# Product-key lookup: part of a one-hot weighting given from VectorE to ScalarE

## The diff under test

VectorE makes the unweighted one-hot columns in the lower half of `B` and not in the upper half, multiplies them by the upper weights into the upper half, and then by the lower weights, in place, for tokens 56 to 127 only. ScalarE does the same in place for tokens 0 to 55, with one instruction of 32 columns for each token, whose scale is a column of `wlT`; it does so after the Exp and ahead of the gate. ScalarE's copy of the lower weights is split: 56 tokens are copied once each, 72 are repeated 8 times. TensorE's picks wait for both engines.

```diff
+ACT_TOKENS = 56
...
-    whT, whX, wlX = t.sb("whT", [P, P], F16), t.sb("whX", [P, P, JL], F16), t.sb("wlX", [P, P, JL], F16)
+    whT, whX, wlX = t.sb("whT", [P, P], F16), t.sb("whX", [P, P, JL], F16), t.sb("wlX", [P, P - ACT_TOKENS, JL], F16)
+    wlT = t.sb("wlT", [P, ACT_TOKENS])
...
                 if finish:
                     wait(pe, c_ab, i - 2, 1)
+                    wait(pe, c_lower, i - 2, 1)
                     pick(i - 2, 0, 2)
...
-                    nc.scalar.copy(wlX[:, :, :], ps_wl.unsqueeze(2).broadcast_to([P, P, JL])).then_inc(c_tc.sem, 1)
+                    nc.scalar.copy(wlT[:, :], ps_wl[:, 0:ACT_TOKENS])
+                    nc.scalar.copy(wlX[:, :, :], ps_wl[:, ACT_TOKENS:].unsqueeze(2).broadcast_to(
+                        [P, P - ACT_TOKENS, JL])).then_inc(c_tc.sem, 1)
...
                     nc.scalar.activation(e[:, :, :], e[:, :, :], ACT.Exp).then_inc(c_e.sem, 1)
+                if spread:
+                    wait(act, c_tc, i - 1, 1)
+                    wait(act, c_upper, i - 1, 1)
+                    for k in range(ACT_TOKENS):
+                        last = nc.scalar.activation(B[:, 1, k, :], B[:, 1, k, :], ACT.Copy, scale=wlT[:, k:k + 1])
+                    last.then_inc(c_lower.sem, 1)
                 if finish:
                     wait(act, c_o, i - 2, 1)
...
-                over_runs = lambda w: w[:, :, :].unsqueeze(2).broadcast_to([P, P, JJ // JL, JL])
-                ch.link(v.tensor_tensor(runs(0), over_runs(colX),
+                over_runs = lambda w: w[:, :, :].unsqueeze(2).broadcast_to([P, w.shape[1], JJ // JL, JL])
+                ch.link(v.tensor_tensor(runs(1), over_runs(colX),
...
-                ch.link(v.tensor_tensor(runs(1), runs(0), over_runs(wlX), ALU.mult))
-                v.tensor_tensor(runs(0), runs(0), over_runs(whX), ALU.mult)
+                ch.link(v.tensor_tensor(runs(0), runs(1), over_runs(whX), ALU.mult))
+                vec.sem_inc(c_upper.sem, 1)
+                rest = runs(1)[:, ACT_TOKENS:, :, :]
+                v.tensor_tensor(rest, rest, over_runs(wlX), ALU.mult)
```

More of the change, by code:

```diff
@@ L1397, in lookup_experts @@
     c_ab = Count(mem, "one_hots_made", 1)
+    c_upper = Count(mem, "upper_columns_made", 1)
+    c_lower = Count(mem, "lower_columns_made", 1)
     c_h = Count(mem, "down_summed", NH)
```

## The program it belongs to

```python
sim = jnp.einsum('pbnhd,hkpd->pbnhk', q, keys)
sx, ix = jax.lax.top_k(sim[0], TOPK)
sy, iy = jax.lax.top_k(sim[1], TOPK)
...
scores, pk = jax.lax.top_k(all_scores, TOPK)
indices = jnp.take_along_axis(all_indices, pk, axis=-1)
wd = table_down[indices]
wu = table_up[indices]
h = jnp.einsum('bnd,bnhkd->bnhk', xn, wd)
h = jax.nn.gelu(h, approximate=False) * jax.nn.softmax(scores, axis=-1)
out = jnp.einsum('bnhk,bnhkd->bnd', h, wu)
```

## Where the time went without the edit

| | before |
|---|---|
| time, median of 3 (lowest to highest) | 4512.21 us (4507.92 to 4512.35) |
| the profiled execution: time, span | 4514.92 us, 4513.2 us |
| TensorE matmul busy | 3879.9 us, 86% |
| VectorE busy | 3405.1 us, 75% |
| ScalarE busy | 2012.8 us, 45% |
| granted TensorE clock, mean | 0.912 |

### One profiled run, no edit

One profiled execution on the slowest core, in us unless ns is written; L12 is line 12 of the kernel. 1 busy time (PEld: TensorE's weight loads), 2 busy tenths in 40 slices (PEclk: granted clock), 3 DMA queues, 4 the chain that ended last, 5 costly groups with the idle time before them and its releaser, 6 DMA issues. The chain is left out here.

```text
span 4513.2 us, 89939 instructions
## 1 busy us (share of the span) xinstructions
PE 3879.9 (86%) x31231; PEld 2437.4 (54%) x31231; DVE 3405.1 (75%) x11060; ACT 2012.8 (45%) x2321; POOL 120.9 (3%) x142
## 2 busy tenths in 40 slices
PE   5899456999989998999899995589888898888988
PEld 4788342333333333333333334488777787777878
DVE  4122455877778787878787872999999999999995
ACT  2011121576666666666667660233433333333332
POOL 0200220000000000000000000000000000000000
PEclk8799777999999999999999996699989899898889
DMA  2588524001010101010101004000000000000000
GB/s 104 195 293 294 197 90 106 1 1 17 1 18 1 17 1 18 1 17 1 17 1 17 1 1 158 7 12 12 17 12 12 12 12 16 13 12 12 12 13 14
DMA packets 95356, 197.83 MB, mean 44 GB/s; under 512 B 16193, under 2 KB 75881, under 8 KB 81769
## 3 DMA queue, kind: packets, MB, share of 16 engines
q1 hardware_dynamic: 84448, 168.40, 12.1%
q0 software_dynamic: 4608, 12.59, 0.8%
q10 hardware_dynamic: 6048, 13.63, 0.8%
HBM read 154.74 MB, written 39.85 MB: 43 GB/s over the span
## 5 line engine op out<-in xcount | busy, mean ns | idle before, releaser
L1070 DVE TENSOR_REDUCE mxc<-sq 128x1 f32<-128x512 f32 (+2 forms) x2394 | 1441.0, 642 | 396.7 <-PE sq L1116 294.7
L999 ACT ACTIVATE pT<-st,abias_pair 128x1024 f32<-128x1024 f32 (+1 forms) x1159 | 1179.8, 1064 | 588.5 <-PE st L1131 441.4
L1116 PE MATMUL sq<-ka,qa 128*128 128x512 f16 (+2 forms) x2394 | 868.2, 373 | 98.7 <-DVE mxc L1070 33.4
L1116 PEld LDWEIGHTS sq<-ka,qa 128*128 128x128 f16 x2394 | 231.6, 97 | 932.2 <-DVE mxc L1070 814.9
L1131 PE MATMUL st<-qa,ka 128*128 128x512 f16 (+1 forms) x2318 | 680.1, 369 | 23.2 <-issue 22.9
L1151 PE MATMUL o<-pT,vpair 128*32 128x512 f32 (+1 forms) x4624 | 594.7, 584 | 0.0
L1529 PE MATMUL ps_up<-arena,G 128*128 128x256 f32 x2048 | 478.3, 397 | 25.1 <-DVE G L1703 25.1
L1488 PE MATMUL ps_down<-xh_t,arena 128*128 128x128 f32 x4096 | 471.7, 276 | 5.6 <-ACT G L1552 5.6
L1488 PEld LDWEIGHTS ps_down<-xh_t,arena 128*128 128x128 f32 x4096 | 465.6, 192 | 13.1 <-ACT G L1552 11.5
L1529 PEld LDWEIGHTS ps_up<-arena,G 128*128 128x128 f32 x2048 | 406.3, 200 | 87.6 <-DVE G L1703 28.5
L1577 ACT ACT_TABLE_LOAD x32 | 41.1, 1283 | 637.7 <-PE ps_up L1529 637.7
(11 more groups left out here) (250 smaller groups left out, 4290.2 us busy)
## 6 DMA issues: line engine op xcount, KB each, us to landing
w<-in_w SPq DMA_DIRECT2D x80, 1024.0 KB
kq<-halves SPq DMA_DIRECT2D x8, 1024.0 KB, 3.9
ka<-kq SPq DMA_DIRECT2D x54, 128.0 KB
qa<-kq SPq DMA_DIRECT2D x54, 128.0 KB
sorted_x<-blank SPq DMA_DIRECT2D x5, 1024.0 KB, 9.0
xs<-sorted_x SPq DMA_DIRECT2D x40, 128.0 KB
sorted_y<-y ACTq DMA_DIRECT2D x40, 128.0 KB, 1.7
x_rows<-in_x SPq DMA_DIRECT2D x4, 1024.0 KB, 9.8
```

Source lines behind the costliest of these rows:

```text
L999: nc.scalar.activation(pT[s % 4][:, :, q0:], st[:, s % 2, :, q0:], ACT.Exp, bias=abias[u][:, hd, kt:kt + 1]).then_inc(c_exp.sem, 1)
L1070: nc.vector.tensor_reduce(mxc[:, hd, a, k:k + 1], sq[:, n % 2, 0:w], AXX, ALU.max).then_inc(c_max.sem, 1)
L1116: last = mm(sq[:, n % 2, 0:w], m.qa[uu][hd][:, q:q + P], m.ka[uu][:, k * QB:k * QB + w], start=True, stop=(k < b))
```

## Timing with the edit

The edit cost 0.65% of the run time.

The change made the kernel slower: 4541.7 us (median of 4, 4541.5 to 4541.77) against 4510.16 us for the kernel before on the same chip, a ratio of 1.0065 with a 95% interval of 1.0052 to 1.0077. The profiled execution has a span of 4540.0 us at a mean granted clock of 0.911, which was 0.912 before.

The account below looks back on a forecast made before the run. VectorE was taken to bound the lookup; 1.0 us saved per tile less about 0.3 for the gate's delay was counted as 0.7 us, 22 us over 31 tiles, giving 4490 us, with a range of 4475 to 4511 us.

Parts of the forecast that it names:

- A gain of some 22 us: Whole lookup: 0.7 us gained per tile of 128 tokens, 22 us over 31 tiles.
- VectorE gives up 1.0 us per tile: VectorE's lower-half multiply: 2.29 us for 128 tokens becomes about 1.3 for 72; at most 32 us over 31 or 32 tiles.
- the small instructions overlap and take 0.21 us each, 12 us together: ScalarE's 56 added multiplies: neighbours overlap, estimated 0.21 us each, about 12 us, ending near 3555.0, before ScalarE is wanted.
- Without overlap: ScalarE's multiplies at 0.31 us each last 17 us, TensorE some 7 us late, near 4620 us; slower by over 0.2%: 0.13.
- the gate comes some 2.1 us late where the up products are short: ScalarE's pause there is 22.50 instead of 25.39 us, so gate, GELU and down products come some 2.1 us late.
- a delay of 2.1 us costs only 0.3 us because it has room: At VectorE's read of the sum of seconds: 2.8 us of room becomes 1.8, so the delay costs about 0.3 us.
- The room that counted: ScalarE's later copies before the offsets: TensorE waits 4.45 us for VectorE, but copies end only about 1 us before that.
- VectorE sets the pace: Lookup stage, about 52 us per tile: VectorE nearly always busy, TensorE and ScalarE have pauses, so VectorE's pace rules.

## Afterwards

### Why the prediction was wrong

A gain of some 22 us was forecast, and the kernel lost 31.5. The main cause of the loss is that ScalarE's 56 small multiplies end 16.7 us after the start of VectorE's spread (the passes that make the one-hot columns), while ScalarE's gate (Silu) behind them could begin at 14.3 us in most steps before. The gate opens a chain that takes 35.2 us back to the next spread: the GELU, the down products, the sum of seconds (the products that VectorE waits for in the middle of its step), the key products, the choice (the products that give the rows and columns to spread), ScalarE's copies of it, the offset products and the last part of VectorE's step. This chain now sets the step, 52.39 us in the mean against 51.50. With 55 of the 56 multiplies left out the kernel took 4500.3 us instead of 4541.7; with 40 tokens on ScalarE it took 4506.4, with 64 it took 4593.7; and with one more multiply of 56 tokens on VectorE it took 4540.3, so VectorE does not set the step.

- That VectorE gives up 1.0 us per tile: nearly right. The multiply went from 2.29 to 1.36 us, and a wait of 0.16 us for the pass before it leaves about 0.8. The kernel before also made its third pass wait for the second, and lost 0.03 us by it (the second ends at 3543.13, the third starts at 3543.16). What is new between the two is VectorE's signal to ScalarE; that the signal makes the wait longer is argued from its place, not shown by a run.
- That the small instructions overlap and take 0.21 us each, 12 us together: right. They are 0.213 us apart, and the 56 took 11.96 us. Its own sum is a little higher, as 0.41 us less 224 columns at 0.83 ns is 0.22. (Without overlap it put the time near 4620 us; by its own terms 7 us less 1.8 of room and 1.0 of saving over 31 tiles is some 130 us, which makes about 4640. This did not occur.)
- That the gate comes some 2.1 us late where the up products are short: right, 2.4 us (14.32 to 16.73).
- That a delay of 2.1 us costs only 0.3 us because it has room: this step failed, and turned the sign. The prediction measured the room at the place where VectorE reads the sum of seconds, 2.8 us. But there TensorE still has its key products to do, 3.6 us, before it makes the choice. In a step of the kernel before whose spread starts at 3487.23 they end just when the choice begins (3520.46), so a later TensorE carries them along undiminished:

```profile
3517.02 3.60 PE L1466 MATMUL ps_sims<-wk,xs_t 128*128 128x512 f32 x8
3520.46 0.22 PE L1505 MATMUL ps_turn<-high,scaled 128*128 128x128 f16 x1
...
3526.79 1.02 ACT L1568 CAST wlX<-ps_up 128x1024 f16<-128x1024 f32 x1
...
3527.61 1.23 DVE L1680 TENSOR_TENSOR past<-pos,first 128x2048 f16<-128x2048 f16 x1
```

The room that counted was the one at ScalarE's copies: the last of them (L1568) ended at 40.6 us after the start of the spread and VectorE was ready for the offset products (L1680) at 41.6, which is 1.0 us, and VectorE's saving of 0.8 us had used most of it. The prediction named that room and then did not charge for it. Counted over the whole way the room is little larger: the chain needed 14.3 + 35.5 = 49.8 us against VectorE's 51.3. With the saving VectorE needs 50.5; with the delay of 2.4 and copies shorter by 0.3 the chain needs 51.9, which is the step measured where the clock is full in the down products. After the change the copies end at 42.4 us in these steps, and the offset products wait for them in all of 19 steps, where they had waited for them in 7 of 19.
- That VectorE sets the pace, so that what it gives up is won: only just true before. The chain behind the gate needed 49.8 us when TensorE's clock was full in the up products, and up to 52.4 us when it was not; VectorE needed 51.3. Eight steps of 23 before the change had slower up products already. With VectorE's saving alone (55 of the 56 multiplies left out) the step became 51.20 us, set by the chain, and 12 us were won of the some 26 that 32 x 0.8 makes.
- The prediction did not reckon with TensorE's clock. In 9 of 23 steps after the change, the up products were short (14.2 us), and the gate then came 2.5 us behind them. In one such step TensorE stood idle 2.58 us in the down products, and then ran on at a mean granted clock of 0.87, with 12.57 us for products that take 10.98 at the full clock. Eight of these nine steps last 53.2 us or more. The idle stretch and the one behind it in the kernel after (us; busy us and count of PE, PEld, DVE, ACT and POOL; granted clock, DMA share, GB/s):

```profile
3564.30:3566.92 2.62, 0.04 (x1) 0.00 (x1) 2.62 (x29) 2.58 (x5) 0.00 (x0) 0.99 0.00 0
3566.92:3579.40 12.48, 12.48 (x98) 12.47 (x99) 10.88 (x90) 3.42 (x6) 0.28 (x1) 0.87 0.00 0
```

That the idle time brought the slow stretch on is argued from its place, not shown by a run of its own.

### What to carry to other kernels

An engine's pause belongs to whatever stands behind it in that engine's order: before filling it, follow the instruction after the pause once around the loop, through every engine, and compare that length with the step, also in its slower steps. VectorE was 96% busy in the lookup, and a second loop was within 3% of its step (49.8 against 51.3 us): relief of the first loop is then worth no more than the difference. Work put in front of a chain's head should end before the earliest time at which that head could begin: here a block of 40 tokens did (13.3 us, before 14.3), and one of 56 did not (16.7).

### What was unexpected of the hardware

In the steps whose stretches are shown, TensorE's granted clock fell for a while, and where it fell decided what that cost. In a step of the kernel before, TensorE waited 4.45 us for VectorE, and the offset products and picks then ran at a mean of 0.50 of full speed, which is 1.2 GHz (the columns are those of the last stretches):

```profile
3528.90:3538.66 9.76, 7.48 (x209) 7.13 (x209) 9.26 (x16) 1.44 (x2) 0.00 (x0) 0.50 0.00 0
3538.66:3555.60 16.94, 16.94 (x66) 14.46 (x67) 16.87 (x19) 0.00 (x0) 0.00 (x0) 0.83 0.00 0
```

The slow stretch lasted into the up products behind them, 16.94 us at a mean of 0.83 where they take 14.0 at the full clock. So the length of a TensorE stage in one step is no constant to reckon with: the up products alone took from 14.0 to 16.9 us within one run.
